# Attention with two single score banks, two banks for the product with V, and the sums read in two steps

## The diff under test

The ring for scores by keys has two banks in place of three, and the product with V two in place of one. The product with V of a step always follows two steps behind its scores. `probs` has five buffers in place of seven. The logarithm of the sums follows step 3 of the next unit, the exponential step 4 (before, both followed step 2), and the multiplication step 5 (before step 3).

```diff
--- before.py
+++ after.py
@@ -22,7 +22,7 @@
 SQRT_DH = float(np.sqrt(512.0))
 WM = 1024
 WE = 512
-SUM_AT, DIV_AT = 2, 3
+SUM_AT, DIV_AT = 3, 5
 
 
 def mm(pe, o, l, r, st, sp):
@@ -252,7 +252,7 @@
     NM = 16384 // WM
     LEAD = 4
     WE2 = 1024 // WE
-    NE, NA = (2, 2) if WE == 1024 else (3, 1)
+    NE, NA = (2, 2)
     d_k = Ring(nc, "a_dk", 8)
     d_qm = Ring(nc, "a_dqm", 2)
     d_qe = Ring(nc, "a_dqe", 2)
@@ -287,8 +287,7 @@
 
     def late(kp):
 
-
-        return max(2, (10 - kp + 1) // 2 if kp < 6 else 0)
+        return 2
 
     def due(s):
 
@@ -298,7 +297,7 @@
         sb = lambda n, sh, dt: st.enter_context(nc.sbuf_tensor(n, sh, dt))
         wf = [sb("wf%d" % i, [128, 512], F32) for i in range(2)]
         wb = [sb("wb%d" % i, [128, 1024], BF16) for i in range(2)]
-        probs = [sb("probs%d" % i, [128, 1024], BF16) for i in range(7)]
+        probs = [sb("probs%d" % i, [128, 1024], BF16) for i in range(5)]
         qm = [sb("qm%d" % i, [128, 512], BF16) for i in range(2)]
         qe = [sb("qe%d" % i, [128, 512], BF16) for i in range(2)]
         racc = sb("racc", [128, 16], F32)
@@ -448,7 +447,7 @@
                         kc = 2 * kp + k
                         v0 = kc * 768 + (h // 2) * 192 + (h % 2) * 64
                         t = mm(pe, A[u % NA][:], V[:, v0:v0 + 128],
-                               probs[s % 7][:, k * 512:k * 512 + 512], kc == 0, kc == 31)
+                               probs[s % 5][:, k * 512:k * 512 + 512], kc == 0, kc == 31)
                     t.then_inc(s_av, 1)
 
                 while issued[0] < due(-1):
@@ -513,12 +512,15 @@
 
             @blk.scalar
             def _(act):
-                def sum_out(u):
+                def log_sum(u):
                     b = (u % 2) * 64
                     act.wait_ge(s_av, 16 * u + 16)
                     wait_pos(act, s_ot, u - 1)
                     act.activation(sums[b:b + 64, :], A[u % NA][64 - b:128 - b, :], AF.Ln,
                                    scale=SQRT_DH).then_inc(s_sum, 1)
+
+                def one_over_sum(u):
+                    b = (u % 2) * 64
                     act.wait_ge(s_sum, 2 * u + 1)
                     act.activation(sums[b:b + 64, :], sums[b:b + 64, :], AF.Exp, scale=-1.0
                                    ).then_inc(s_sum, 1)
@@ -527,12 +529,15 @@
                     for k in range(WE2):
                         act.wait_ge(s_rb, s * WE2 + k + 1)
                         if k == 0:
-                            wait_pos(act, s_av, s - 6)
-                        act.activation(probs[s % 7][:, k * WE:k * WE + WE], R[(s * WE2 + k) % NE][:],
+                            wait_pos(act, s_av, s - 4)
+                        act.activation(probs[s % 5][:, k * WE:k * WE + WE], R[(s * WE2 + k) % NE][:],
                                        AF.Exp).then_inc(s_exp, 1)
                     if s % 16 == SUM_AT and s >= 16:
-                        sum_out(s // 16 - 1)
-                sum_out(NU - 1)
+                        log_sum(s // 16 - 1)
+                    if s % 16 == SUM_AT + 1 and s >= 16:
+                        one_over_sum(s // 16 - 1)
+                log_sum(NU - 1)
+                one_over_sum(NU - 1)
 
 
 def stage_o(nc, K):
```

## The program it belongs to

```python
scores = jnp.einsum('bhqd,bhkd->bhqk', q, k)
attn = jax.nn.softmax(scores, axis=-1) / jnp.asarray(HEAD_DIM ** 0.5, x.dtype)
out = jnp.einsum('bhsl,bhlv->bhsv', attn, v)
```

## The kernel as it stood

| | before |
|---|---|
| median of 3 runs | 2706.52 us (2705.67 to 2707.32) |
| profiled execution, its own time | 2710.51 us |
| its span (slowest core) | 2708.8 us |
| cores' spans | 2691.9 to 2708.8 us |
| PE busy, share of the span | 2441.6 us, 90% |
| DVE busy | 1154.7 us, 43% |
| ACT busy | 815.9 us, 30% |
| from 900 to 1000 us (attention): PE, DVE, ACT busy | 92.35, 88.56, 77.06 us |
| granted TensorE clock there | 1.00 |
| waits of PE for `probs` (ACT) between 560 and 1340 us | 42.1 us in 32 waits, the longest 1.4 us |

### One profiled run, no edit

The page is one execution under the profiler, slowest core; times in us unless marked ns, Lnnn a source line. Parts: engine busy times, 40 slices in busy tenths (PEclk is TensorE's granted clock), DMA queues, the critical chain, the costliest instruction groups (busy, mean ns, idle before and its releaser), DMA issues. The chain is left out here.

```text
span 2708.8 us, 36130 instructions; the slowest of 8 cores (2691.9 to 2708.8 us)
## 1 busy us (share of the span) xinstructions
PE 2441.6 (90%) x11664; PEld 1107.0 (41%) x11664; DVE 1154.7 (43%) x1498; ACT 815.9 (30%) x1380; POOL 534.8 (20%) x471
## 2 busy tenths in 40 slices
PE   4999899997999999999978887579999989999996
PEld 2344344442444444444424444234444434444443
DVE  1101200008888888888858776011121221121123
ACT  0001000003777777777754555000000200000002
POOL 1332243335222222222223545100000000000000
PEclk9999999997999999999989898789999999999998
DMA  8966787745355554555556775872222579322247
GB/s 265 268 155 164 216 242 218 212 130 123 109 152 162 159 157 147 159 157 149 165 172 237 250 260 205 283 252 86 78 70 76 157 266 308 118 70 78 70 155 264
DMA packets 176950, 471.64 MB, mean 174 GB/s; under 512 B 15618, under 2 KB 23938, under 8 KB 163586
## 3 DMA queue, kind: packets, MB, share of 16 engines
q1 hardware_dynamic: 170580, 424.77, 52.0%
q10 hardware_dynamic: 6192, 44.57, 4.3%
HBM read 359.70 MB, written 101.19 MB: 170 GB/s over the span
## 5 line engine op out<-in xcount | busy, mean ns | idle before, releaser
L29 PE MATMUL pf<-wbf,x2T 128*128 128x512 bf16 x4096 | 920.1, 382 | 57.0 <-DMA wbf<-wbb_d 44.6
L487 DVE TENSOR_REDUCE racc<-sS 128x1 f32<-128x1024 f32 x512 | 611.8, 1222 | 69.8 <-PE sS L29 59.8
L29 PEld LDWEIGHTS pf<-wbf,x2T 128*128 128x128 bf16 x4096 | 401.6, 98 | 554.8 <-issue 84.0
L531 ACT ACTIVATE probs<-rb 128x512 bf16<-128x512 f32 x1024 | 547.4, 598 | 166.7 <-PE rb L29 165.8
L966 DVE TENSOR_TENSOR r<-pf,r 128x512 bf16<-128x512 f32 x128 | 86.1, 672 | 757.9 <-PE pf L29 757.7
L29 PE MATMUL pp<-OT,w_bf 128*128 128x512 bf16 x1536 | 359.2, 387 | 46.3 <-DVE w_bf L199 39.5
L29 PE MATMUL rb<-qe,kTa 128*128 128x512 bf16 x1024 | 321.4, 380 | 46.5 <-ACT probs L531 45.1
L29 PE MATMUL sS<-kTa,qm 128*128 128x512 bf16 x1024 | 312.9, 388 | 21.5 <-DVE racc L487 13.9
L29 PE MATMUL a<-probs,V 128*128 128x512 bf16 x1024 | 289.9, 380 | 0.2 <-ACT probs L531 0.2
L139 POOL CAST OT<-xstg 128x2048 bf16<-128x2048 f32 x96 | 181.7, 1893 | 409.7 <-PE pp L29 243.9
L386 POOL CAST wb<-wf 128x512 bf16<-128x512 f32 x256 | 156.7, 613 | 513.3 <-DMA wf<-wbT 512.5
(11 more groups left out here) (67 smaller groups left out, 1136.5 us busy)
## 6 DMA issues: line engine op xcount, KB each, us to landing
xstg<-xrot SPq DMA_DIRECT2D x96, 1024.0 KB, 7.5
wbf<-wbb_d SPq DMA_DIRECT2D x160, 512.0 KB, 3.8
wf<-wbT SPq DMA_DIRECT2D x256, 256.0 KB, 3.3
wbb_d<-wb SPq DMA_DIRECT2D x128, 256.0 KB, 3.5
xt<-xrow SPq DMA_DIRECT2D x16, 2048.0 KB, 9.4
out<-ost ACTq DMA_DIRECT2D x32, 1024.0 KB, 11.3
x2r_d<-xr SPq DMA_DIRECT2D x16, 1024.0 KB, 11.8
x2T_d<-x2t SPq DMA_DIRECT2D x16, 1024.0 KB, 13.5
```

Of the source, the lines that this page charges most:

```text
L29: return pe.matmul(o, l, r, start=st, stop=sp, skip_group_check=True)
L487: dve.reduce_max(racc[:, (q % 2) * 8 + c:(q % 2) * 8 + c + 1], S[i % 2][:], AX.X, negate=True).then_inc(s_sr, 1)
L531: act.activation(probs[s % 7][:, k * WE:k * WE + WE], R[(s * WE2 + k) % NE][:], AF.Exp).then_inc(s_exp, 1)
```

## Timing with the edit

Change in run time: +0.49%.

| | before | after |
|---|---|---|
| median | 2706.51 us (2705.67 to 2707.32) | 2720.32 us (2719.98 to 2721.18) |
| ratio to before | | 1.0049, interval 1.0033 to 1.0065 |
| span of the slowest core, profiled execution | 2708.8 us | 2718.3 us |
| PE busy, whole span | 2441.6 us | 2465.6 us |
| one unit, mean of 31 | 23.70 us | 24.01 us |

The kernel became slower by 13.8 us (2720.32 - 2706.51), 0.5%. The forecast was 2690 us, between 2672 and 2714 us.

A forecast was written before the change was run, and what follows sets the result against it. TensorE was taken to set the pace: 20.6 + 0.6 + 2.0 + 0.1 - 0.1 = 23.2 us a unit against 23.7, 16 us less over 31 units. Forecast 2690 us, between 2672 and 2714 us.

The forecast's parts named there:

- The wait that is added: Each step's second score block waits for the previous step's second exponential; 0.25 us lag shared by two steps, 2.0 us a unit.
- The stalls that are removed: TensorE's stalls, mostly at a unit's start where products with V are held back; about 2.4 us a unit.
- The sums: Logarithm and exponential of the sums, put into different steps where ScalarE has idle time; 0.1 us a unit left.
- the predicted unit of 23.2 us: 20.6 matmul steps + 0.6 transposes + 2.0 added wait + 0.1 sums - 0.1 absorbed at the transposes, against 23.7 us before.
- The gain of 16 us: Time saved over 31 units, at 0.5 us less a unit.
- The way to the other side: Second score block loses the full 0.25 us every step; 62 us longer, about 2752 us; chance of slower 0.20.

## Afterwards

### Why the prediction was wrong

The main cause of the 13.8 us is the score bank that was given away. With two score banks in place of three, and nothing else changed, the kernel before took 2764.2 us, 58.7 us more. The rest of the change gives most, not all, of that back: with the second bank for the product with V, the fixed distance of two steps and the later sums (still in one step) it took 2736.1 us, 28 us less; splitting the sums over two steps brought it to the changed kernel, 2718.8 us by its ratio on the same base, 17 us less. 58.7 - 28 - 17 leaves some 13 us, the 1.0049 measured. (The 28 us belong to several edits together, the five `probs` buffers among them; they were not taken apart. The buffers cost no wait that the trace shows: on all eight cores every wait of over 0.15 us of an exponential of the changed kernel is for a score block.) And when the second score block was issued behind the scores by queries, with the same two banks, the changed kernel took 2682.5 us, 36 us less, and was faster than the kernel before: the loss is the wait of the second block for its bank.

This wait was in the prediction's sum, and with the right size. The step that failed is the other term: it took all stalls of a unit, about 2.4 us, as removed, where 1.93 us were what the change takes away; and it allowed 0.1 us for the two sum instructions, which cost 0.40 us.

Point by point, in us a unit:

- **The wait that is added** was right in mechanism and size. The prediction said that the bank of a step's second score block comes free 0.25 us after TensorE wants it, and that two successive steps share this lag: 2.0 us a unit. The trace shows steps of 1.29 and 1.54 us in turn, 0.125 us a step. A unit of 24.01 us holds 21.1 us of matmuls (16 x 1.29 + 0.46 for the transposes), 0.45 us at the step with two pairs of scores by queries and 0.4 us at the sums; 2.0 us remain for this wait. The prediction also took off 0.1 us that the step with the transposes was to absorb. That did not show: the step before it and itself take 1.30 and 1.59 us (starts at 895.11, 896.41 and 898.00 us), and as the transposes (0.46 us) stand there in place of a pair of matmuls (0.43 us), the full lag is still in them.
- **The stalls that are removed** were where the sum failed first. The prediction took the difference between 23.7 us and the matmuls, about 2.4 us, said that most of it sits at the unit's start, and then took all of it off. Only 1.93 us were the catching up at the unit's start: the seven steps from the one with the sums on take 10.96 us before, and seven plain ones 9.03 us. Another part is TensorE's wait for VectorE's row maxima in the one step of a unit that has two pairs of scores by queries: it takes 2.17 to 2.18 us in most units before and after alike, 0.45 us over its matmuls, and the waits for the maxima between 560 and 1340 us total 13.7 us before and 12.7 us after.
- **The sums** were the second error: 0.1 us was allowed, and leaving both instructions out saves 0.40 us. The prediction set each instruction (0.59 and 0.63 us) against ScalarE's idle 0.2 us a step and gave no reason why so little of the rest would reach TensorE. With two banks the second score block waits for the second exponential of the step before, so a delay of ScalarE's reaches TensorE: the three steps around the two instructions take 4.64 us, where three plain ones take 4.25 us.
- **The end of the stage** was not in the sum. The last 20 steps have no scores by queries any more; there ScalarE sets the pace of the kernel before: it runs 14 exponentials without a pause, in 6.97 us, about 1 us a step. With two banks a step takes 1.27 us, and ScalarE waits 0.18 us in each. Timeline of ScalarE at the end, the kernel before:

```profile
1393.93 6.97 ACT L531 ACTIVATE probs<-rb 128x512 bf16<-128x512 f32 x14 [0.21 <-PE rb L29]
```

The changed kernel, same stretch:

```profile
1395.34 1.09 ACT L533 ACTIVATE probs<-rb 128x512 bf16<-128x512 f32 x2 [0.18 <-PE rb L29]
1396.61 1.08 ACT L533 ACTIVATE probs<-rb 128x512 bf16<-128x512 f32 x2 [0.18 <-PE rb L29]
```

With the stalls at the last unit's start taken along, in which the kernel before loses more, the time from the last copy of the maxima to the end of the stage is 2.2 us longer.

Put together, 0.45 us at the step with two pairs and 0.3 us more at the sums make the predicted unit of 23.2 us into 23.95 us, against 24.01 measured. The gain of 16 us rested on 0.5 us a unit, the difference of two terms of about 2 us, and the two slips together are larger than that. The way to the other side that the prediction named (the lag not shared, 2752 us) is not what happened: the lag is shared.

### What to carry to other kernels

A stall total got as "period minus busy" may be booked as removable only after it has been read, for each wait in it, what ends it; here a fifth of it (0.45 of 2.4 us a unit) waited for another engine and stayed. A buffer that is freed late in a step can be cheaper to want later than to double: moving one matmul 0.43 us back in its step was worth 36 us, and with it the kernel with two score banks was 23 us faster than the one with three. Where a small net gain is the difference of two large terms, a range must allow for an error in each.

### What the runs showed of the hardware

TensorE's busy time rose while the kernel got slower: from 900 to 1000 us it is 92.35 us before and 95.50 us after, at a granted clock of 1.00 in both. Windows of the kernel before and of the changed one (length; busy time and instructions of PE, PEld, DVE, ACT, POOL; clock; DMA share; GB/s):

```profile
900.00:1000.00 100.00, 92.35 (x424) 40.85 (x423) 88.56 (x93) 77.06 (x143) 23.23 (x38) 1.00 0.49 151
900.00:1000.00 100.00, 95.50 (x416) 39.57 (x415) 88.32 (x92) 76.91 (x142) 22.07 (x36) 1.00 0.49 151
```

Most of the wait of 0.25 us counts as busy: the two score blocks of a late pair start 0.46 us apart in place of 0.22 us, and the first is shown with 0.38 us, so only 0.08 us are idle. The count of matmuls in the window (416 against 424) and the busy time of the weight loads show the loss; the idle time before the weight loads does not, for between 560 and 1340 us it is 230.5 us in the changed kernel and 233.1 us in the one with the second block issued later, which is 36 us faster. The Trainium skill, "Perfetto Trace Analysis", section "Identifying the Most-Contended Engine", says that matmul busy share is not a good measure of how close one is to the limit and names the weight loads' busy share, beside the share of the peak FLOPs, as a better one. This trace agrees, with weight loads at 39.57 us after and 40.85 before; from 700 to 1300 us they are busy 225.5, 238.2, 243.9 and 249.1 us in the kernels that took 2764.2, 2718.8, 2705.5 and 2682.5 us.

A bank that comes free 0.25 us too late does not lengthen every step equally here, but makes steps of two lengths in turn, 1.29 and 1.54 us. How the two split can differ: without the sum instructions some units show 1.47 and 1.37 us in turn. Two successive steps take 2.83 to 2.84 us together either way, which is two plain steps and one lag.
